# Two expert stages of a four-stage kernel: the down products as plain float32 products, and the gate of all four experts of a gated tile multiplied by VectorE alone

## The diff under test

- W2 of both stages stays plain float32: `w2a` and `w2b` are loaded whole by SP, and 8 + 4 splits (and their staging loads) are gone. `split_step` moves the other 8 splits to tiles 19 to 47; before, 12 of them lay at tiles 3 to 47.
- `hh` and `hl` become one float32 `hT`: one copy by ACT (`copy_a`, `copy_b`); `low_a` and `low_b` are gone. `turn` and `down` wait for that copy (`a_hh`, `b_hh`).
- The down product is one product of 128 columns per block, in one accumulator of 128 columns per tile. `rows_half` is gone; `rows_out` is a DVE copy that itself waits for the down product and for `y_st`, the store that last used `yo`.
- In B, ACT's two multiplications by `w4` are gone, and DVE multiplies each of the four experts with its weight in one operation.

```diff
-        w2a = part(region1, 1, 2 * AW)
+        w2a = plain[:, 2 * AW:3 * AW]
-        w2b = part(region2, 2, 2 * BW)
+        w2b = staged[:, 4 * BW:5 * BW]
...
         def split_step(k):
-            return 4 * (k - NRAW_A) + 3
+            return 4 * (k - NRAW_A) + 19
...
+            for e in range(0, EA, 2):
+                sp.dma_start(w2a[:, e * FA:(e + 2) * FA], a_w2[:, e * FA:(e + 2) * FA]).then_inc(in_w2a, 16)
...
             load_raw(NRAW_A)
             load_raw(NRAW_A + 1)
+            sp.dma_start(w2b, b_w2).then_inc(in_w2b, 16)
...
-            def rows_out(q, j, pair, copied, count, done):
-                eng.wait_ge(copied, count)
+            def rows_out(q, j, pair, down, count, done):
+                eng.wait_ge(down, count)
+                if j < 2 and q >= 2:
+                    eng.wait_ge(y_st[q % 2], 16 * (q // 2))
                 odd = j % 2
-                yv = y_ps[pair % 2][:].rearrange("p (t s d) -> p t s d", t=2, s=2)
-                dst = yo[:, q % 2, (j - odd) * P:(j + 1) * P].rearrange("p (t d) -> p t d", t=odd + 1)
-                v.tensor_tensor(dst, dst, yv[:, 0:odd + 1, 0, :], ALU.add).then_inc(done, 1)
+                v.tensor_copy(yo[:, q % 2, (j - odd) * P:(j + 1) * P], y_ps[pair % 2][:, 0:(odd + 1) * P]).then_inc(done, 1)
...
             def gate_b(m):
                 q, j = group_b(m)
-                eng.wait_ge(b_sw, m + 1)
+                eng.wait_ge(b_sg, m + 1)
...
-                ew = ESC * P
-                v.tensor_tensor(zb[:, m % 2, 0:ew], hid_ps[1 + m % 2][:, 0:ew], sg[:, m % 2, 0:ew], ALU.mult)
-                for e in range(ESC, EG):
+                for e in range(EG):
                     es = slice(e * P, (e + 1) * P)
                     ins = v.scalar_tensor_tensor(zb[:, m % 2, es], hid_ps[1 + m % 2][:, es], w4[:, (QA + q) % 3, j, e:e + 1],
                                                  sg[:, m % 2, es], op0=ALU.mult, op1=ALU.mult)
...
-            def high_a(n):
+            def copy_a(n):
                 eng.wait_ge(a_hT, n + 1)
                 if n >= 2:
                     eng.wait_ge(a_down, n - 1)
-                a.activation(hh[:, n % 2, :], hid_ps[2 + n % 2][:], ACT.Copy).then_inc(a_hh, 1)
+                a.activation(hT[:, n % 2, :], hid_ps[2 + n % 2][:], ACT.Copy).then_inc(a_hh, 1)
...
                 a.activation(sg[:, m % 2, :], hid_ps[0][:], ACT.Silu).then_inc(b_sg, 1)
-                q, j = group_b(m)
-                eng.wait_ge(b_sg, m + 1)
-                eng.wait_ge(w_sel, weights_done(QA + q, j))
-                for e in range(ESC):
-                    es = slice(e * P, (e + 1) * P)
-                    ins = a.activation(sg[:, m % 2, es], sg[:, m % 2, es], ACT.Identity, scale=w4[:, (QA + q) % 3, j, e:e + 1])
-                ins.then_inc(b_sw, 1)
...
                 for e in range(EG):
                     es = slice(e * P, (e + 1) * P)
-                    t.matmul(y[:, c0:c0 + 2 * P], hh[:, m % 2, es], w2b[:, bass.ds(g * (2 * BT) + e * 2 * P, 2 * P)],
-                             start=e == 0, stop=False)
-                    ins = t.matmul(y[:, c0:c0 + P], hl[:, m % 2, es], w2b[:, bass.ds(g * (2 * BT) + e * 2 * P, P)],
-                                   start=False, stop=e == EG - 1)
+                    ins = t.matmul(y[:, c0:c0 + P], hT[:, m % 2, es], w2b[:, bass.ds(g * BT + e * P, P)],
+                                   start=e == 0, stop=e == EG - 1)
```

More of the change, by code:

```diff
@@ L76, in build @@
         X = sb("X", [P, NB * BT])
+        with nc.sbuf_tensor("plain", [P, 4 * EA * FA], F32) as plain:
+            pass
         region1 = sb("region1", [P, 4 * EA * FA], F32R)
@@ L331, in build @@
         NRAW_B = len(raw_src)
-        FOLD = range(NRAW_A + EB // EQ, NRAW_B)
+        FOLD = range(NRAW_A, NRAW_B)
         raw_src.append((c_w, flat(wch), flat(wcl)))
@@ L1019, in _ @@
             v.tensor_copy(pick[:], spread(pickcol[:], [1, 3], [0, P])).then_inc(consts, 1)
-            for k in range(SPLIT_P, 12):
+            for k in range(SPLIT_P, NRAW_A):
                 split_low(k)
@@ L1193, in _ @@
             x_low_first(0, 1)
-            for k in range(12, NRAW_A):
-                split_low(k)
             x_low_first(0, 2)
-            low_a(0)
             for n in range(NA):
@@ L1200, in _ @@
                 q, j = group_a(n)
-                last = n == SA - 1
-                if last:
-                    rows_out(q, j, pair_of(group_a, n)[0], a_yc, pair_of(group_a, n)[0] + 1, a_y)
-                if n + 1 < NA:
-                    low_a(n + 1)
-                if ends_pair(n, SA) and not last:
-                    rows_out(q, j, pair_of(group_a, n)[0], a_yc, pair_of(group_a, n)[0] + 1, a_y)
+                if ends_pair(n, SA):
+                    rows_out(q, j, pair_of(group_a, n)[0], a_down, n + 1, a_y)
                 if j == 0 and q + 1 < QA:
@@ L1543, in _ @@
                 unfold(k)
-            for k in range(EA, NRAW_A):
-                split_high(k)
             def x_high_first(q, k):
@@ L1620, in _ @@
             relu(1)
-            high_a(0)
+            copy_a(0)
             for n in range(NA):
@@ L1630, in _ @@
                 if n + 1 < NA:
-                    high_a(n + 1)
-                if ends_pair(n, SA) and not last:
-                    rows_half(q, j, pair_of(group_a, n)[0], a_down, n + 1, a_yc)
+                    copy_a(n + 1)
                 if j == 0 and q + 1 < QA:
@@ L1640, in _ @@
                         split_high(k)
-                for k in range(NRAW_A + 2, NRAW_B):
-                    if n == split_step(k - 2) and k in FOLD:
+                for k in range(NRAW_A, NRAW_B):
+                    if n == split_step(k - 2):
                         if k == FOLD.start:
```

89 lines of the change are left out of this document (24 added, 65 removed).

## The computation

```
# stage A: 8 experts, 2 of them per token
combine = top-2 of softmax(context @ Wg)               # per token and expert
h = relu(x @ W1[e] + b1[e])                            # 128 -> 512
out = sum_e combine[e] * (h @ W2[e] + b2[e])           # 512 -> 128, the down product
# stage B: 16 experts in 4 groups, 4 of them per token, in 2 groups
h = silu(x @ W1[e].T + b1[e]) * (x @ W3[e].T + b3[e])  # 128 -> 128
out = sum_e w[e] * (h @ W2[e].T + b2[e])               # the down product
```

## Baseline

| | us |
|---|---|
| median of 3 runs (lowest, highest) | 847.07 (844.62, 847.20) |
| the profiled execution | 848.14 |
| its span in the profile | 846.1 |
| PE busy in the span | 748.0 (88%) |
| DVE busy | 636.1 (75%) |
| ACT busy | 502.2 (59%) |
| POOL busy | 400.5 (47%) |

### Its profile

How to read it: one execution, slowest core, us unless ns; L and a number is a source line. 1 busy time by engine, 2 the same in 40 slices (tenths; PEclk the granted TensorE clock), 3 DMA queues, 4 the chain that set the end, 5 groups by cost and what they waited for, 6 DMA issues and landing times.

```text
span 846.1 us, 17576 instructions
## 1 busy us (share of the span) xinstructions
PE 748.0 (88%) x5374; PEld 573.4 (68%) x5374; DVE 636.1 (75%) x1875; ACT 502.2 (59%) x990; POOL 400.5 (47%) x462
## 2 busy tenths in 40 slices
PE   6589999997988897988799999789999998997997
PEld 4467888887877686876688888545555554554775
DVE  5969765675587586779767786687888888894896
ACT  2745666565744565875466776354555555555796
POOL 5356776176002777510367760355775344555000
PEclk9789999998999998999899999899999999998899
DMA  9396688862113238112125220244545454441011
GB/s 314 104 309 183 216 290 259 266 223 78 49 40 100 70 88 349 49 26 73 43 64 156 81 70 15 78 112 118 147 134 141 125 167 126 121 117 33 12 38 50
DMA packets 96496, 106.55 MB, mean 126 GB/s; under 512 B 12724, under 2 KB 70468, under 8 KB 95127
## 3 DMA queue, kind: packets, MB, share of 16 engines
q1 hardware_dynamic: 76856, 78.04, 29.2%
q0 software_dynamic: 8608, 18.22, 8.2%
q10 hardware_dynamic: 10944, 9.18, 4.1%
HBM read 69.21 MB, written 36.18 MB: 125 GB/s over the span
## 4 chain that ended last, share of the span: by engine, by line
PE 43%; DVE 19%; POOL 17%; issue 10%; DMA 5%; ACT 4%; SPq 2%; DVEq 0%; POOLq 0%; ACTq 0%
POOL yg L657 5%; POOL xr L648 4%; PE y_ps L2165 3%; PE y_ps L2066 3%; POOL a_slots L627 3%; PE hid_ps L2051 2%; PE hid_ps L2141 2%; PE hid_ps L2153 2%; PE hid_ps L2142 2%; PE tr_ps L2221 2%; PE hid_ps L2035 2%; PE y_ps L1936 2%; DVE negmax L1333 2%; POOL rstd L789 1%; DMA xr<-a_tokens,idx_sa 1%
## 5 line engine op out<-in xcount | busy, mean ns | idle before, releaser
L648 POOL DMA_INDIRECT xr<-b_tokens,idx_sb x70 | 67.3, 961 | 118.2 <-DVE idx_sb L909 95.7
L1936 PE MATMUL y_ps<-region,hh 128*128 x312 | 84.1, 347 | 9.2 <-DVE hl L1145 8.7
L1333 DVE TENSOR_REDUCE negmax<-hid_ps 128x4 f32<-128x512 f32 x128 | 85.6, 683 | 6.4 <-PE hid_ps L2142 6.0
L1145 DVE TENSOR_TENSOR hl<-hid_ps,hh 128x512 fp32r<-128x512 f32 x78 | 53.8, 689 | 44.6 <-ACT hh L1576 41.2
L657 POOL DMA_INDIRECT yg<-a_rows,idx_a x64 | 62.5, 977 | 38.3 <-issue 38.3
L679 POOL DMA_INDIRECT yg<-b_rows,idx_b x64 | 61.3, 958 | 37.9 <-issue 36.2
L2066 PE MATMUL y_ps<-region,hh 128*128 x280 | 76.3, 349 | 0.1
L2142 PE MATMUL hid_ps<-region 128*128 128x512 f32 x128 | 76.0, 595 | 0.0
L1570 ACT ACTIVATE zb<-hid_ps 128x512 f32<-128x512 f32 x78 | 46.5, 596 | 44.9 <-PE hid_ps L1916 43.2
L1668 ACT ACTIVATE sg<-hid_ps 128x512 f32<-128x512 f32 x70 | 41.8, 597 | 50.6 <-PE hid_ps L2037 48.8
L1936 PEld LDWEIGHTS y_ps<-region,hh 128*128 128x128 f32 x312 | 59.5, 191 | 15.9 <-issue 15.5
(11 more groups left out here) (359 smaller groups left out, 2305.3 us busy)
## 6 DMA issues: line engine op xcount, KB each, us to landing
region<-k_strips SPq DMA_DIRECT2D x128, 64.0 KB
region<-k_strips SPq DMA_DIRECT2D x32, 256.0 KB, 3.0
region<-hl SPq DMA_DIRECT2D x128, 64.0 KB
k_strips<-k_halves SPq DMA_DIRECT2D x24, 256.0 KB
region<-nought SPq DMA_DIRECT2D x6, 1024.0 KB, 13.8
a_rows<-yo SPq DMA_DIRECT2D x20, 256.0 KB, 2.9
b_rows<-yo SPq DMA_DIRECT2D x18, 256.0 KB, 2.1
staged<-a_w_in SPq DMA_DIRECT2D x16, 256.0 KB, 6.1
```

Source lines behind the costliest of these rows:

```text
L648: g.indirect_dma_start(xr[:, q % 3, j * RB:j * RB + w], None, src, bass.IndirectOffsetOnAxis(ap=rows.bitcast(U32), axis=0)).then_inc(x_til ...
L1333: v.tensor_reduce(negmax[:, s % 2, b, :], hid_ps[b % 2][:].rearrange("p (i k) -> p i k", i=HG), AX, ALU.max, negate=True).then_inc(c_max, 1)
L1936: t.matmul(y[:, c0:c0 + 2 * P], hh[:, n % 2, cs], w2a[:, bass.ds(e * (2 * FA) + c * 2 * P, 2 * P)], start=c == 0, stop=False)
```

## Timing with the edit

New time over old: 0.966, so faster.

The changed kernel takes 817.95 us in the median (10 runs, 813.83 to 822.67) where the kernel before takes 847.14 (10 runs): a ratio of 0.966 with a 95% interval of 0.963 to 0.969, or 29 us less. The forecast was 814 us with a range of 797 to 838. The profiled execution took 815.55 us (before: 848.14), so by chance it shows 3.4 us more gain than the medians.

The account below looks back on a forecast made before the run. No one engine was taken to bound both stages: GpSimd, TensorE and VectorE hold stretches in turn. The stretches' gains summed to -33 us from 848.14, giving 815, predicted as an 814 us median, range 797 to 838.

Parts of the forecast that it names:

- the likeliest case: Both expert stages: GpSimd and transfers keep holding their parts, the rest gets faster; chance 0.57, spanning 803 to 827 us.
- five signs: Changed profile: shorter product, earlier power and gather, earlier gathers of A's rows, longer TensorE waits, almost no VectorE waits 198-267.
- the price of the form: Down product of every tile: the plain form takes 0.87 us to the next group instead of 0.95, 0.08 less.
- 198 to 267, forecast -11: Stretch held by TensorE: waits -4.6, form -1.7, clock -2.4, other idle time and last routing step -2.3 us.
- The 2.4 for the clock: Stretch 198 to 267: half of the 4.8 us of low-clock time would be won.
- 346 to 414, forecast -8: Stretch where VectorE's background work delays transposes: VectorE -5.4, form -1.3, clock -1.3 us.
- Start to 160, forecast -8: First stretch: GpSimd's list brings gathers some 5.5 us earlier, then 7 tiles without waits give -2.5 us.
- 160 to 198 and 267 to 346, forecast 0 and -1: Stretches held by GpSimd's queue, 30 and 71 us of issues: nothing in the first, -1 us for a waiting power.
- 414 to 540, forecast -5: Stretch held by TensorE: form 36 x 0.08 = -2.9 us, and 2 of 7.2 us idle.
- The gate: Tiles of B: VectorE takes 0.18 us more per tile for four experts; ScalarE's dropped multiplications give nothing beyond a hidden earlier start.
- The slower rival: Down product follows its columns or passes and takes 1.27 us, 0.40 more: 858 us in all; chance 0.05.
- the case of 788: Rival: GpSimd doesn't hold, so all TensorE idle time and 12 us of form are won, -59 us; chance 0.13.

Follow-up runs that it names:

- e3: The kernel before without VectorE's subtraction, the down product keeping its old form but fed rounded hidden values instead of their rest: 826.53 us, ratio 0.976.
- e12: The changed kernel with VectorE's whole subtraction back on its old operands; only the next transposes wait for it, not the down product: 834.12 us, ratio 0.987.
- e11: The changed kernel with VectorE's whole subtraction back on its old operands, result unused, and TensorE's old waits for it: 835.78 us, ratio 0.989.
- e4: The changed kernel with ScalarE's wait for a weight and its copy, and VectorE's subtraction behind it, put back in tile 3: 819.39 us, ratio 0.968.
- e6: The changed kernel with only the first of two gathers of A's result rows per block, 32 gathers fewer on GpSimd: 804.28 us, ratio 0.948.
- e7: The changed kernel with GpSimd's first routing power ahead of the third block's gathers and VectorE's sum of that block moved to B's tile 13: 812.39 us, ratio 0.960.
- e1: The changed kernel with the old gate, ScalarE again multiplying two experts' silu by their weights: 820.35 us, ratio 0.968.
- e2: The kernel before with only the new gate, all four experts weighted on VectorE: 846.53 us, ratio 0.999.
- e5: The changed kernel with each tile's down product issued twice into the same sum: 920.54 us, ratio 1.087.

## Afterwards

### Why the prediction came out

Time and cases: the likeliest case, GpSimd holding its parts and the rest getting faster, is what happened. The prediction's five signs: the product in 0.87 us to the next group (0.89, but see below); the power at 61 (59.49) and its gather at 65 (64.14); the gathers of A's rows at 156 (157.17); longer waits than 4.17 and 5.04 (4.78 and 5.27); almost no waits for VectorE up to 267. Four of them are there. The fifth is there by half: of TensorE's 6.0 us of waits for VectorE in that stretch 3.0 are left, the product's 4.6 are gone, and the largest now is one of 1.96 us at 245.87, at the end of the routing. Of the 8.8 us in 6 waits of the transposes in 346 to 414, whose staying was to prove the forecast wrong, 4.7 us in 3 waits are left. And the sum had a wrong term.

**The step that failed is the price of the form:** "both forms are 8 loads and 8 matmuls ... and the new one is 0.08 us shorter". The sum used it for 21, 16 and 36 tiles, 5.9 us together. e3 and the changed kernel show it at 0 in A and 0.02 in B. Each row was read rightly. But a group's length up to the next start holds also what is done at its borders, and I compared one border only. What the old product takes longer, the new one adds ahead of its first matmul. By the four passes that the Trainium skill's page FP8 and Floating Point Precision (TensorE Precision Notes) counts, an estimate by columns is that the product would have grown by a third; the trace does not agree, the period of a tile of A grew by 0.01 us.

**198 to 267, forecast -11, measured -6.1.** Here sit three of the overrated terms. The 21 x 0.08 = 1.7 are nothing. The 2.4 for the clock are not there: the stall ahead became longer and not shorter (4.78 against 4.17), so the clock behind it is again 0.93. And the waits of 4.6 us and the 2.3 of other idle time, 6.9 together, gave 3.6 (TensorE's idle time fell from 6.6 to 3.0): a tile that loses its wait for VectorE can wait for it at another place. e12 shows this, where 9.7 us of waits removed gave back 1.7 by the medians.

**346 to 414, forecast -8, measured -8.4.** The reason given holds: the 10 tiles of B from 24 on take 43.3 us before and 36.9 after, 6.4 less, where I had 16 x 0.34 = 5.4 for VectorE's time; without the subtraction (e3) they take 38.0, and with it back in the changed kernel (e11) 41.9. That the sum came out is in part luck: the 1.3 for the form's price is nothing in it, and the excess of VectorE's term filled it.

**Start to 160, forecast -8, measured -7.1.** The shape was right, GpSimd's list starts 6 us earlier. But that this alone brings the result is too simple: e4 puts 5 of these microseconds back and loses 1.5 at the end. With 2.13 us instead of 2.3 to 3.9 in the tiles 3, 4, 5, 7, 8 and 9, TensorE came forward too, and both masters moved together. (Tile 3 itself starts 1.5 us earlier, of which up to 0.9 differs between executions of the kernels with the change.) The gathers of A's rows start when the first half's rows are stored, and these moved by 7.1 because TensorE's tiles did too.

**160 to 198 and 267 to 346, forecast 0 and -1, measured -1.1 and -1.9.** GpSimd holds, as e6 and e7 show from two sides.

**414 to 540, forecast -5, measured -4.0.** The 36 x 0.08 = 2.9 of it are at most 0.7. What came in their place are shorter waits in few tiles: 34 and 35 (1.0 us together), 46, 56 and 62 (1.6).

**The gate.** Forecast at 0.18 us per tile on VectorE and nothing on ScalarE's side. e1 and e2 agree with nothing in total. Where VectorE is late there is a cost, of half that size: B's tiles 24 to 33 take 44.2 us in e2 against 43.3 in the kernel before, and 36.0 in e1 against 36.9 in the changed kernel, 0.1 us per tile both times. In e2 the other tiles of B take 2.9 us less; that ScalarE's shorter way to the gate brings this is argued, not shown.

The slower rival, the product at 1.27 us, is out by e5: its price is 0.90. The range's lower end was called halfway to the case of 788; halfway from 814 would have been 801.

### What to carry to other kernels

Price a changed form by the period of whole undisturbed tiles, or by doubling it in place, and not by the length of its rows: here 0.07 us of a row were only moved across its border. A wait of TensorE names where VectorE is late, not what it would give: take the work away and most of the wait goes, take the wait away and the work shows up at the next one. And where a list on GpSimd holds TensorE, a better order moves the wait (5 of 12 us kept), while fewer entries remove it.
